# The shift rows are sent by GpSimd's software queue instead of the sync engine's queue

**Profile.** One profiled execution on the slowest core, in us unless ns is written; L12 is line 12 of the kernel. 1 busy time (PEld: TensorE's weight loads), 2 busy tenths in 40 slices (PEclk: granted clock), 3 DMA queues, 4 the chain that ended last, 5 costly groups with the idle time before them and its releaser, 6 DMA issues.

```text
span 394.7 us, 8038 instructions
## 1 busy us (share of the span) xinstructions
PE 289.1 (73%) x2352; PEld 216.1 (55%) x2353; DVE 238.3 (60%) x726; ACT 172.7 (44%) x354; POOL 172.5 (44%) x300
## 2 busy tenths in 40 slices
PE   0576796979797979989877320799999999995000
PEld 0365342536363635555534210699999999995000
DVE  5458863858687783898523326266676666663460
ACT  2064264657576664768662211233434343331042
POOL 4354400031656554465753775034343444444173
PEclk9979568989989895999965555699999999999555
DMA  6146734252526260622300002111111111110702
GB/s 176 43 126 197 203 101 103 83 120 70 135 85 145 73 159 30 165 69 79 109 2 2 21 27 89 34 51 43 54 35 54 35 49 51 35 39 7 213 27 80
DMA packets 29355, 31.73 MB, mean 80 GB/s; under 512 B 3663, under 2 KB 24786, under 8 KB 28320
## 3 DMA queue, kind: packets, MB, share of 16 engines
q1 hardware_dynamic: 26416, 26.80, 25.9%
q0 software_dynamic: 2336, 4.34, 3.2%
q10 hardware_dynamic: 576, 0.27, 0.2%
HBM read 22.19 MB, written 9.52 MB: 80 GB/s over the span
## 4 chain that ended last, share of the span: by engine, by line
PE 52%; DVE 12%; DMA 12%; POOL 10%; issue 7%; ACT 5%; SPq 1%; POOLq 0%; ACTq 0%; DVEq 0%
PE ps L644 18%; DMA stacks<-shiftT 9%; PE ps L655 9%; PE ps L497 7%; PE ps L483 5%; PE ps L470 4%; DVE neg_max L850 4%; POOL routed_rows L1176 3%; PE ps L454 2%; PE ps L519 2%; PE ps L506 1%; DMA stacks<-routed_results 1%; PE ps L635 1%; DVE ctx_sb L870 1%; POOL x_rn L1122 1%
## 5 line engine op out<-in xcount | busy, mean ns | idle before, releaser
L850 DVE TENSOR_REDUCE neg_max<-ps 128x2 f32<-128x512 f32 x128 | 85.3, 685 | 34.0 <-PE ps L470 33.3
L708 ACT ACTIVATE probs<-ps 128x512 f32<-128x512 f32 x128 | 74.4, 596 | 52.0 <-PE ps L483 50.8
L644 PE MATMUL ps<-rT,w_now 128*128 128x128 f32 x624 | 77.7, 279 | 0.0
L1255 POOL DMA_INDIRECT routed_results<-res,dest x39 | 45.3, 1162 | 73.8 <-DVE res L1044 73.5
L644 PEld LDWEIGHTS ps<-rT,w_now 128*128 128x128 f32 x624 | 74.5, 196 | 0.0
L483 PE MATMUL ps<-stacks 74*128 74x256 bf16 x256 | 54.9, 303 | 13.5 <-DMA stacks<-shiftT 13.2
L470 PE MATMUL ps<-stacks 72*128 72x256 bf16 x256 | 55.4, 305 | 4.6 <-DVE neg_max L850 4.5
L497 PE MATMUL ps<-probs,v_aug 128*32 128x256 f32 x512 | 44.0, 446 | 1.1 <-ACT probs L708 1.1
L655 PE MATMUL ps<-down_sb,hidT 128*128 x312 | 41.3, 275 | 0.0
L1050 DVE COPY w_now<-gate_up_sb 128x1024 f32 x39 | 27.1, 694 | 23.5 <-issue 23.3
L786 ACT ACTIVATE rT<-ps,norms_sb 128x128 f32<-128x128 f32 x39 | 17.8, 457 | 52.5 <-PE ps L635 52.5
(11 more groups left out here) (145 smaller groups left out, 380.7 us busy)
## 6 DMA issues: line engine op xcount, KB each, us to landing
stacks<-qk_parts SPq DMA_DIRECT2D x42, 192.0 KB
gate_up_sb<-gate_up_dram SPq DMA_DIRECT2D x8, 512.0 KB, 7.4
qk_parts<-gate_up_sb SPq DMA_DIRECT2D x16, 192.0 KB, 3.3
rows_in<-routed_rows SPq DMA_DIRECT2D x39, 66.0 KB, 1.9
down_sb<-down_dram SPq DMA_DIRECT2D x8, 256.0 KB, 9.1
stacks<-routed_results SPq DMA_DIRECT2D x8, 256.0 KB, 4.9
stacks<-qk_parts SPq DMA_DIRECT2D x12, 96.0 KB
out_dram<-stacks SPq DMA_DIRECT2D x8, 128.0 KB, 1.9
```

Of the source, the lines that this page charges most:

```text
L644: last = nc.tensor.matmul(bank_[p][:, k * P:k * P + P], w_now[:, p, half * INTER + k * P:half * INTER + k * P + P], rT[:, p, :], start=Tru ...
L708: nc.scalar.activation(probs[:, h % 8, :, :].rearrange("p t s -> p (t s)"), ps_exp[h % 2][:, :], ACT.Exp, scale=SCALE).then_inc(s_exp, 1)
L850: nc.vector.tensor_reduce(neg_max[:, b % 2, :, h:h + 1], ps_max[h % 2][:, :].rearrange("p (t k) -> p t k", t=QT), AX.X, ALU.max, negate=Tr ...
L1255: nc.gpsimd.indirect_dma_start(out=ys[:, :], out_offset=bass.IndirectOffsetOnAxis(ap=dest[:, p:p + 1], axis=0), in_=res[:, p, :], in_offse ...
```

**Timings so far.**

- median of the runs: 392.83 us
- the profiled execution: its time, its span: 396.51 us, 394.7 us
- busy: TensorE, VectorE, ScalarE, GpSimd: 289.1, 238.3, 172.7, 172.5 us
- mean granted TensorE clock of the span: 0.83
- granted clock 106.4 to 111.0 us, 111.0 to 121.0 us: 0.63, 1.00
- TensorE (L483) idle for `stacks<-shiftT`, 55 to 200 us: 13.2 us in 6 waits, the longest 3.3 us
- exponential scores of head 8 of batch 2 begin on TensorE: 97.27 us
- weights of an expert issued by sync before half 0 of batch 3: 97.18 and 97.66 us
- half 0 of batch 0 issued by sync: 43.30 us, landed 3.50 us later
- GpSimd's last prologue work (two DMAs, L1207): 43.85 to 45.21 us

**Task.**

```python
x = hidden_state                                   # 8 batches x 256 tokens x 128, 16 heads of 8
x = x + layernorm(attention(layernorm(x)))         # softmax(q k / sqrt(128)) v, then w_o
def ffn(x):
    h = x + layernorm(x, ln1) @ attn_w.T
    t = layernorm(h, ln2)
    top_vals, top_idx = top_k(t @ gate_w.T, 2)     # 8 experts, two for each token
    rw = softmax(top_vals)
    return h + sum over e of comb[:, e] * (silu(t @ gate[e].T) * (t @ up[e].T)) @ down[e].T
out = x + layernorm(ffn(layernorm(x)))
```

**Modification.** The issue of both halves moves from the sync engine's program to GpSimd's. On GpSimd half 1 of batch n is the first thing of step n, and half 0 of batch n+1 follows `copy_rows` and comes ahead of `x2`. Waits, tiles and shapes stay as they are.

```diff
--- before.py
+++ after.py
@@ -357,12 +357,6 @@
                 wait(sp, s_sexp_ps, (b - STACKS + 1) * HEADS)
                 stack_rows(b, 0, HEADS, s_stack[b % STACKS])
 
-            def shift_rows(b, f):
-
-                sp.wait_ge(s_shT, 2 * b + f + 1)
-                sp.dma_start(q_stack[STACK:STACK + SHIFT_ROWS, b % STACKS, HD * f:HD * f + HD, :], shiftT[:, f, :]
-                             ).then_inc(s_shin[f], 16)
-
             def expert_weights(e):
                 for w_sb, w in ((gate_up_sb, gate_up), (down_sb, down)):
                     share = w.shape[1] // EXPERTS
@@ -381,20 +375,15 @@
                     stack(1)
                     send_parts(4)
                     send_parts(5)
-                    shift_rows(0, 0)
                     send_parts(6)
                     send_parts(7)
                     for b in range(NB):
                         sp.wait_ge(s_parts[b], 32)
                     return
-                if e:
-                    shift_rows(n, 1)
                 if n + 2 < NB:
                     stack(n + 2)
                 if e:
                     expert_weights(n)
-                if m:
-                    shift_rows(n + 1, 0)
 
             pipeline(step)
 
@@ -1124,6 +1113,12 @@
                 nc.gpsimd.tensor_tensor(x_rn[:, 1, first:last], neg_mean[:, first:last], x_rn[:, 0, first:last],
                                         ALU.mult).then_inc(s_xnb, 1)
 
+            def shift_rows(b, f):
+
+                pool.wait_ge(s_shT, 2 * b + f + 1)
+                nc.gpsimd.dma_start(q_stack[STACK:STACK + SHIFT_ROWS, b % STACKS, HD * f:HD * f + HD, :], shiftT[:, f, :]
+                                    ).then_inc(s_shin[f], 16)
+
             def x2(b):
                 wait(pool, s_yn, 2 * b + 2)
                 nc.gpsimd.tensor_tensor(x2_sb[:, tiles_of(b), :], yn[:, :, :], x_sb[:, tiles_of(b), :], ALU.add).then_inc(s_x2, 1)
@@ -1205,6 +1200,8 @@
                     for p in range(2):
                         first_row = EXPERTS * REGION + p * P // 2
                         nc.gpsimd.dma_start(xs[first_row:first_row + P // 2, :], cst[0:P // 2, C_PAD:C_PAD + ROW]).then_inc(s_scat[p], 16)
+                if e:
+                    shift_rows(n, 1)
                 tail = d and not e
                 if d:
 
@@ -1216,6 +1213,8 @@
                     rstd(C, y_mv, y_ve, neg_mean_y, y_r, y_nb, s_ymv, s_yve, s_yr, s_ynb)
                 if d and not tail:
                     copy_rows(D_)
+                if m:
+                    shift_rows(n + 1, 0)
 
                 if tail and c:
                     scatter(D_ - 1, 0, 1)
```

**Estimate beforehand.** TensorE was taken to bound the attention batches, stopped by half 0's landing. Batches 1 and 2 gain 2 x 2.8 us, batch 0's start loses about 2, five periods take 100 to 105 against 104: net about -4, 389 us, range 380 to 401.

**Effect.** Slower: a run takes 7.9% more time than it did.

The changed kernel takes 425.03 us (median of four runs, 421.25 to 439.78) against 391.75 us before, measured beside it: a ratio of 1.079, with a 95% interval of 1.070 to 1.089. It is slower, by about 31 us. The profiled execution after was itself the longest, 439.78 us (span 437.7 us, mean granted clock 0.76), so its rows tell where the time goes, and sizes are taken from the ratio. Executions of one kernel fall into faster ones and slower ones at a lower granted clock, and every ratio here compares the faster ones alone, while the medians are over all.

What follows compares the result with a forecast made beforehand.

Steps and rivals of the forecast that it cites:

- half 0 would be freed: Attention batches: half 0 lands late only from sharing the sync engine's queue with bulk; moving it removes 13.2 us of TensorE idling.
- sending the bulk some 5 us earlier is a gain: Sync engine, no longer waiting for half 1 of the shift, sends stack and weights some 5 us earlier, counted as helping.
- 2 to 3 us to land amid the stack and the weights: Half 1 on GpSimd's queue: landing time after issue during the bulk, putting it there at about 117.5 us.
- a gain of 2.8 us each: Batches 1 and 2: an unhindered batch takes 17.8 us against 20.6 us, so they gain 2 x 2.8 us.
- The time at which TensorE wants half 1: At head 8: TensorE, taken to have had head 8 at 97.27 us, would want half 1 at 115.1 us if unhindered.
- a new stall: From batch 3 on, TensorE waits about 2 us for half 1, with its slower clock, in place of the old stall.
- The five later periods: The five batch periods after batches 1 and 2 follow the GpSimd loop: 20 to 21 us each, 100 to 105 in all, against 104.
- GpSimd's order would decide from batch 3 on: GpSimd works in order, so half 1 stands behind four scatters and comes about 2 us late from batch 3.
- The 1 us that half 0 should add ahead of x2: In GpSimd's in-order program, issuing half 0 puts about 1 us ahead of x2, which began at 101.37 us.
- The start: First half of batch 0, now behind GpSimd's clearing work, lands about 2 us later.
- The clock: TensorE's clock falls to 0.63 of full in the 4.6 us after an idle at the batch boundary.
- The strongest way to the other side: Half 1 lands another 2 us late behind the scatters' traffic, clock low longer, five times: near 402 us; no separate chance given.

**Why the prediction was wrong.**

The main cause of the 8% loss is the order in which transfers reach the 16 DMA engines, not the engine that issues them. The removed waits had kept the next stack and the expert's weights (1.92 MB) behind half 1 of the shift. Without them the bulk starts at the start of the step, half 1 is issued into its middle, and in batches 0 to 5 it lands 5.7 to 7.3 us after its issue. TensorE wants it about 4 us after ScalarE has copied it, which is 2 to 5 us after the issue (in one batch issued at 104.13 us, wanted at 108.06, landed at 111.38), so it stalls at head 8 in seven of the eight batches, in six of them for this reason: with the start, 27.1 us of waits for shift rows against 13.2 us before. With all transfers left on the sync engine and only the bulk sent ahead of half 1, the kernel took 419.9 us, 6.8% above before, where the whole change cost 7.9%.

- That half 0 would be freed was right in the changed kernel: it lands in about 2 us. The reason given, that it stood in one queue behind the bulk, was wrong. With half 0 alone moved to GpSimd's queue and the bulk sent as before, it still took 4.7 to 5.9 us to land in batches 1 to 5 and the kernel took 400.5 us (ratio 1.012). It is free in the changed kernel because the bulk has drained by then (in one batch the bulk was through at about 111 us, and half 0 was issued at 118.46).
- That sending the bulk some 5 us earlier is a gain was the step that failed. I put half 1 at "2 to 3 us to land amid the stack and the weights"; it took 5.7 to 7.3 us. Two batches that I gave a gain of 2.8 us each have stalls of 3.10 and 3.37 us at head 8 instead, and batch 0, the one before them, has a stall of 2.22 us.
- The time at which TensorE wants half 1 was also read wrong, and by this a stall on GpSimd's side came out too small. The table of the kernel before gives 97.27 us for the first exponential scores of head 8 of batch 2. From head 0 at 85.80 us, the rows of this line follow at 87.92, 88.78, 90.51, 91.27, 92.59, 93.03 and 94.16, so head 8 is this one, and 97.27 is head 9:

```profile
95.71 0.38 PE L483 MATMUL ps<-stacks 74*128 74x256 bf16 x2
```

With it the forecast's own sum has half 1 wanted at 113.5 us instead of 115.1, and a new stall of 4 us a batch instead of about 2. The five later periods were put at 20 to 21 us each; in the profiled execution of the changed kernel, batches 2 to 5 took 27 to 28 us each.

- That GpSimd's order would decide from batch 3 on was wrong for most of it. From batch 3 on GpSimd issues half 1 about 2 us late, behind the scatters (copied by ScalarE at 131.03 us, issued at 133.26), but it lands with the end of the bulk anyway. Only in the last batch, where no stack is loaded, does the order cost a stall of its own: copied at 231.96, issued at 236.48, landed at 238.50, 3.67 us of waiting. With both halves on ScalarE's hardware queue, which skips all of this, the kernel still took 417.8 us (ratio 1.047). The order shows only once the bulk is smaller: with the weights held back until half 1 had landed (404.77 us), the late issue cost 8.5 us of stalls in three batches.
- The 1 us that half 0 should add ahead of x2 is not seen: x2, the sum that GpSimd makes of `yn` and `x_sb`, waited 0.85 us for ScalarE's `yn` after the DMA in any case (in the kernel before it began at 101.37 us):

```profile
119.98 0.72 POOL L1124 TENSOR_TENSOR x_sb<-yn,x_sb 128x256 f32<-128x256 f32 x1 [0.85 <-ACT yn L671]
```

- The start: half 0 of batch 0 landed at 49.11 us against 46.80, 2.3 us late, as forecast (2 us).
- The clock was undersized. In the kernel before, a stall of 2.17 us at the batch boundary (TensorE goes on at 106.47 us) was followed by 0.50 of full clock until about 110.5 us, some 4 us (length, TensorE busy, granted clock, share of the DMA engines' time, GB/s):

```profile
106.40:108.00 1.60, 1.53 (x18) 0.73 0.00 0
...
110.00:111.00 1.00, 1.00 (x9) 0.72 0.15 51
111.00:112.00 1.00, 1.00 (x11) 1.00 0.06 17
```

After a stall of 3.10 us at head 8 (TensorE goes on at 85.53 us) the changed kernel stays at 0.50 for 15 us, while TensorE is busy in the records:

```profile
85.50:88.00 2.50, 2.46 (x15) 0.50 0.00 0
...
98.00:100.00 2.00, 2.00 (x20) 0.50 0.19 33
100.00:101.00 1.00, 1.00 (x11) 0.50 0.51 197
101.00:102.00 1.00, 1.00 (x10) 0.94 0.48 156
```

So the waits are only part of the loss, and the lower clock is the rest. It can be sized in two kernels that kept every transfer on the sync engine, from the first exponential scores to the last, where TensorE executes the same matmuls. With the whole bulk ahead of half 1 (419.9 us) this stretch was 25.8 us longer than before: 15.3 us of waits for shift rows and 10.3 us of TensorE's busy time, at a mean clock of 0.79 against 0.88. With only the stack ahead of half 1 (410.26 us) it was 15.3 us longer with the same waits in sum (13.3 us), and all of it was busy time, at 0.76. A good part of that falls at the start: in the kernel before the clock rose to 1.00 at 56 us, and in this one TensorE stalled 4.86 us at head 8 of batch 0, at 0.50, and stayed at 0.50 until 76.6 us. In the changed kernel the split is known only from its profiled execution of 439.78 us, where the clock weighs more (172.6 us of busy time for these matmuls, against 138.5 before). No run changed the clock by itself.

The Trainium skill, "TensorE: Matmul & The Clock Gate", section "What's actually happening", describes the 1.2 GHz as the state after idleness, which activity lifts to 2.4 GHz. The rows above show both levels, as 0.50 and 1.00 of full clock. In these kernels the length of the low stretch does not follow the length of the stall: 3.10 us of stall went with 15 us of low clock after it, and in the run with all transfers on the sync engine and the bulk ahead of half 1, 5.44 us of stall with under 5 us. What decides it is not shown.

The strongest way to the other side named 402 us, by half 1 landing 2 us late behind the scatters' traffic. It had the right transfer and the wrong traffic, and was 23 us short.

What stays open: how the remaining 1 to 3 points divide between GpSimd's order, the start and chance. The intervals of the change (1.070 to 1.089) and of the order alone (1.062 to 1.075) overlap.

Whether the small transfer's data waits, or only its completion, can be read from the DMA packets that the traces recorded, and both occur. Through ScalarE's queue, the half issued at 99.40 us, amid the bulk, had its first data packet at 105.62 us, 6.2 us after its issue; with no bulk in flight the first packet came 1.3 us after the issue. With half 0 alone on GpSimd, the half issued at 145.93 us had its data packets 1.4 us after the issue, and still landed only after 4.71 us, when the last of the 16 DMA engines had posted its completion.

The Trainium skill, "DMA: Bandwidth & Descriptors", section "Queues, rings and completion order", states two rules that bear on this: each DMA engine takes turns between its queues by packets; and an engine's completion increment lands only after every earlier write of that engine, in any queue. The half issued at 145.93 us agrees with both, with early data (1.4 us) and a late landing (4.71 us). The one issued at 99.40 us does not agree with the first, as its data started only 6.2 us after its issue; there the measurement decides, and where the data waited until then stays open.

**What to carry to other kernels.**

A wait that stands ahead of a bulk load in an issuing engine's program also orders traffic: when a transfer is moved to another engine, ask what its old wait was holding back, and what that bulk will now meet. In this kernel a queue of its own did not protect a small transfer with a deadline (7.4 to 9.5 us to land in ScalarE's queue); little bulk in flight at its issue did (about 2 us). Both halves have about 4 us from ScalarE's copy until TensorE wants them, and the bulk takes over 10 us of every step, so moving the bulk only chooses which half it meets. And a late issue that costs nothing behind a long bulk can cost once the bulk is made shorter. Count the instructions of a loop from its first one before a time is given to one of them: here one head too far took 1.6 us off a forecast stall.

**What the runs showed of the hardware.**

- An 8 KB transfer lands in 1.9 to 2.0 us where no bulk is in flight and in 5.7 to 7.3 us when issued through GpSimd's queue amid a bulk of 1.92 MB; through ScalarE's hardware queue, issued at once, it took 7.4 to 9.5 us amid the same bulk. I had not expected a separate queue to be worth so little.
- The same total of stalls can cost differently: 13.2 us of waits for shift rows went with a mean clock of 0.88 over the attention batches, and 13.3 us in other places with 0.76, which was 15.5 us more of TensorE's busy time for the same matmuls.
- Amid the bulk, an 8 KB transfer's data can start 1.4 us after its issue and its completion come at 4.7 us, and in another queue the data itself can start only 6.2 us after its issue.
